# One-pass normalisation of the latent rows, their scaling divided between VectorE and ScalarE, and weight low parts divided between GpSimd and VectorE

**Trace summary.** The page is one execution under the profiler, slowest core; times in us unless marked ns, Lnnn a source line. Parts: engine busy times, 40 slices in busy tenths (PEclk is TensorE's granted clock), DMA queues, the critical chain, the costliest instruction groups (busy, mean ns, idle before and its releaser), DMA issues. The chain is left out here.

```text
span 1459.9 us, 25250 instructions
## 1 busy us (share of the span) xinstructions
PE 1390.5 (95%) x8758; PEld 1134.9 (78%) x8758; DVE 851.5 (58%) x1429; ACT 794.5 (54%) x1229; POOL 848.2 (58%) x731
## 2 busy tenths in 40 slices
PE   4899999999999999999999999999998789999998
PEld 2478888888788888888888888888887467766664
DVE  7355656566556566655665666656554256657554
ACT  1346656666556666656665666656655312346652
POOL 3457767777667777676777777767765425110002
PEclk9999999999999999999999999999999899899999
DMA  5666675667576676656677666766767380369994
GB/s 194 224 108 125 115 138 103 125 120 132 114 129 116 111 132 110 142 101 131 111 130 122 120 127 123 130 122 108 141 104 158 112 308 17 130 218 368 352 363 154
DMA packets 115221, 218.46 MB, mean 150 GB/s; under 512 B 13312, under 2 KB 49152, under 8 KB 108928
## 3 DMA queue, kind: packets, MB, share of 16 engines
q1 hardware_dynamic: 111920, 209.00, 63.7%
q0 software_dynamic: 1280, 4.20, 0.9%
q10 hardware_dynamic: 1872, 3.41, 0.6%
HBM read 132.67 MB, written 16.78 MB: 102 GB/s over the span
## 5 line engine op out<-in xcount | busy, mean ns | idle before, releaser
L593 POOL TENSOR_TENSOR p_parts<-probs,p_parts 128x512 fp32r<-128x512 f32 x256 | 343.4, 1361 | 247.1 <-ACT p_parts L652 247.0
L652 ACT ACTIVATE p_parts<-probs 128x512 fp32r<-128x512 f32 x256 | 147.7, 625 | 243.8 <-PE banks L902 235.0
L760 DVE TENSOR_TENSOR probs<-banks,probs 128x1024 f32<-128x1024 f32 x128 | 156.7, 1224 | 159.5 <-ACT probs L660 159.5
L701 ACT ACTIVATE probs<-probs 128x1024 f32<-128x1024 f32 x128 | 135.9, 1062 | 151.3 <-POOL probs L600 151.0
L854 PE MATMUL banks<-wv_hi,x_hi 128*128 128x512 f32 x512 | 207.8, 406 | 4.6 <-PEq L170 4.6
L855 PE MATMUL banks<-wv_lo,x_hi 128*128 128x512 f32 x512 | 202.4, 395 | 0.0
L869 PE MATMUL banks<-x_hi,wk_hi 128*128 128x512 f32 x512 | 201.9, 394 | 0.0
L856 PE MATMUL banks<-wv_hi,x_lo 128*128 128x512 f32 x512 | 201.4, 393 | 0.0
L898 PE MATMUL banks<-p_parts,v_hi 128*65 128x128 f32 x1024 | 192.9, 224 | 8.2 <-POOL p_parts L593 8.2
L871 PE MATMUL banks<-x_hi,wk_lo 128*128 128x512 f32 x512 | 199.5, 390 | 0.0
L870 PE MATMUL banks<-x_lo,wk_hi 128*128 128x512 f32 x512 | 199.3, 389 | 0.0
(11 more groups left out here) (283 smaller groups left out, 2701.0 us busy)
## 6 DMA issues: line engine op xcount, KB each, us to landing
queries<-q_scratch SPq DMA_DIRECT2D x256, 128.0 KB, 6.0
keys<-wo_room SPq DMA_DIRECT2D x128, 256.0 KB, 5.6
keys<-turned_odd SPq DMA_DIRECT2D x128, 256.0 KB, 5.6
row_room<-in_ctx SPq DMA_DIRECT2D x64, 256.0 KB, 6.2
wo_room<-in_down SPq DMA_DIRECT2D x10, 1024.0 KB, 7.2
wo<-in_gate SPq DMA_DIRECT2D x8, 1024.0 KB, 8.3
gate_raw<-in_up SPq DMA_DIRECT2D x8, 1024.0 KB, 9.8
up_raw<-in_gate SPq DMA_DIRECT2D x7, 1024.0 KB, 9.3
```

What stands on the lines that cost most here:

```text
L593: nc.gpsimd.tensor_tensor(p_parts[:, 1, j, :], probs[:, pair % 2, j, :], p_parts[:, 0, j, :].bitcast(F32), ALU.subtract).then_inc(p_lo_rea ...
L760: nc.vector.tensor_tensor(mine, ps_s[:, :, :, 0, :].rearrange("p j i n -> p (j i) n"), mine, ALU.add).then_inc(s_taken, 1)
```

**Old kernel.**

| what | before |
|---|---|
| time, median of 3 | 1460.37 us (1459.29 to 1460.53) |
| the profiled execution | 1461.61 us, span 1459.9 us |
| busy share of the span: TensorE, VectorE, ScalarE, GpSimd | 95%, 58%, 54%, 58% |
| `prepare`: first matmul of the queries, first matmul of `attend` | 23.81 us, 60.78 us |

**Reference program.**

```python
def _layernorm(x, axis=-1, eps=1e-05):
    m = jnp.mean(x, axis=axis, keepdims=True)
    v = jnp.var(x, axis=axis, keepdims=True)
    return (x - m) / jnp.sqrt(v + eps)
...
def layer_norm(x, g, b):                      # EPS = 1e-05
    mu = jnp.mean(x, axis=-1, keepdims=True)
    var = jnp.mean(jnp.square(x - mu), axis=-1, keepdims=True)
    return (x - mu) * jax.lax.rsqrt(var + EPS) * g + b
...
lat = layer_norm(latents, ln_lat_g, ln_lat_b)   # latents = _layernorm(x)
ctx = layer_norm(context, ln_ctx_g, ln_ctx_b)
q = (lat @ Wq).reshape(b, n, HEADS, DHEAD).transpose(0, 2, 1, 3)
kv = ctx @ Wkv
...
x = x + attention(q, k, v)
x = x + linear_attention(_layernorm(x))
x = x + experts(_layernorm(x))
```

**Change tried.** The second pass over the latents is left out: the variance of the normalised rows is worked out as v * rstd * rstd, a second power gives its factor, and the rows are normalised once, with the product of both factors. The variances of the context tiles move ahead of the latents' scaling. VectorE scales batches 0 and 1, ScalarE batches 2 and 3, ahead of its weight pieces. Low parts of the even weight pieces stay on GpSimd, those of the odd ones go to VectorE, with a semaphore for each of the two raw buffers.

```diff
--- before.py
+++ after.py
@@ -183,6 +183,8 @@
         mean_var = sb("a_mean_var", [P, BATCH, 2])
         var_eps = sb("a_var_eps", [P, BATCH])
         rstd = sb("a_rstd", [P, BATCH])
+        rstd_again = sb("a_rstd_again", [P, BATCH])
+        scale = sb("a_scale", [P, BATCH])
         lat_t = sb("lat_t", [P, KT, TOKENS])
         ones = sb("ones", [P, ROW_TILES, HEADS, 1])
         q_stage = sb("q_stage", [P, 2, BATCH, 2, QUERIES], F32R)
@@ -194,7 +196,7 @@
         wq_landed = sem("a_wq_landed")
         raw_landed = [sem(f"a_raw_landed{i}") for i in range(2)]
         raw_hi = sem("a_raw_hi")
-        raw_lo = sem("a_raw_lo")
+        raw_lo = [sem(f"a_raw_lo{i}") for i in range(2)]
         const_ready = sem("a_const_ready")
         ones_ready = sem("a_ones_ready")
         dve_step = sem("a_dve_step")
@@ -235,7 +237,7 @@
 
             def load_piece(n):
                 if n >= 2:
-                    sp.wait_ge(raw_lo, n - 1)
+                    sp.wait_ge(raw_lo[n % 2], n // 2)
                 w, k = pieces[n]
                 sp.dma_start(w_raw[:, n % 2], d[w][k * P:(k + 1) * P, :]).then_inc(raw_landed[n % 2], 16)
 
@@ -260,26 +262,25 @@
             nc.gpsimd.affine_select(out=keep["ident"][:], in_=keep["ident"][:], compare_op=ALU.not_equal, fill=1.0,
                                     base=0, pattern=[[-1, P]], channel_multiplier=1).then_inc(const_ready, 1)
 
-            def latent_power(r):
+            def latent_power(r, out):
                 pool.wait_ge(var_ready, r + 1)
-                nc.gpsimd.tensor_tensor(rstd[:], var_eps[:], keep["minus_half"][:, 0:BATCH], ALU.pow).then_inc(rstd_ready, 1)
+                nc.gpsimd.tensor_tensor(out, var_eps[:], keep["minus_half"][:, 0:BATCH], ALU.pow).then_inc(rstd_ready, 1)
 
             def weights_low(n):
                 pool.wait_ge(raw_hi, n + 1)
                 nc.gpsimd.tensor_tensor(piece("lo", n), w_raw[:, n % 2], piece("hi", n).bitcast(F32),
-                                        ALU.subtract).then_inc(raw_lo, 1)
-
-            latent_power(0)
-            latent_power(1)
+                                        ALU.subtract).then_inc(raw_lo[0], 1)
+
+            latent_power(0, rstd[:])
+            latent_power(1, rstd_again[:])
             for i in range(ROW_TILES):
                 row_tile_power(nc, rows, pool, i, i)
             weights_low(0)
-            weights_low(1)
             for i in range(ROW_TILES):
                 row_tile_low(nc, rows, pool, i, 0, i)
-                weights_low(i + 2)
-            for n in range(ROW_TILES + 2, len(pieces)):
-                weights_low(n)
+                if i % 2 == 0:
+                    weights_low(i + 2)
+            weights_low(6)
             for i in (ROW_TILES, ROW_TILES + 1):
                 row_tile_power(nc, rows, pool, i, i - ROW_TILES)
 
@@ -298,6 +299,13 @@
             act.wait_ge(const_ready, 4)
 
             nc.scalar.activation(keep["v_hi"][:, :, :, DHEAD:DHEAD + 1], ones[:], ACT.Copy).then_inc(ones_ready, 1)
+            act.wait_ge(small_landed, 16 * 4)
+            for b in range(BATCH // 2, BATCH):
+                act.wait_ge(tr_ready, b + 1)
+                for t in range(KT):
+                    out = nc.scalar.activation(lat_t[:, t, b * P:(b + 1) * P], ps[:, b, t * P:(t + 1) * P], ACT.Identity,
+                                               bias=lat_b[:, t:t + 1], scale=lat_g[:, t:t + 1])
+                out.then_inc(lat_ready, 1)
             weights_high(0)
             weights_high(1)
             for m in range(PAIRS):
@@ -319,50 +327,54 @@
 
 
 
-            def latent_variances(r):
-                for b in range(BATCH):
-                    if r == 0:
-                        dve.wait_ge(x_landed[b], 16)
-                    stat = nc.vector.bn_stats(stats[:, b, :], x_in[:, b, :])
-                link(stat)
-                for b in range(BATCH):
-                    stat = nc.vector.bn_aggr(mean_var[:, b, :], stats[:, b, :])
-                link(stat)
-                nc.vector.tensor_scalar(var_eps[:], mean_var[:, :, 1], EPS, None, ALU.add).then_inc(var_ready, 1)
-
-            def latent_norm(r):
-                dve.wait_ge(rstd_ready, r + 1)
-                for b in range(BATCH):
-                    nc.vector.tensor_scalar(x_in[:, b, :], x_in[:, b, :], mean_var[:, b, 0:1],
-                                            rstd[:, b:b + 1], ALU.subtract, ALU.mult).then_inc(norm_ready, 1)
-
-            latent_variances(0)
+            def weights_low(n):
+                dve.wait_ge(raw_hi, n + 1)
+                nc.vector.tensor_tensor(piece("lo", n), w_raw[:, n % 2], piece("hi", n).bitcast(F32),
+                                        ALU.subtract).then_inc(raw_lo[1], 1)
+
+            for b in range(BATCH):
+                dve.wait_ge(x_landed[b], 16)
+                stat = nc.vector.bn_stats(stats[:, b, :], x_in[:, b, :])
+            link(stat)
+            for b in range(BATCH):
+                stat = nc.vector.bn_aggr(mean_var[:, b, :], stats[:, b, :])
+            link(stat)
+            nc.vector.tensor_scalar(var_eps[:], mean_var[:, :, 1], EPS, None, ALU.add).then_inc(var_ready, 1)
             for i in range(2):
                 measure_row_tile(nc, rows, dve, i, i, 1)
-            latent_norm(0)
-            dve.wait_ge(norm_ready, BATCH)
-            latent_variances(1)
+
+            dve.wait_ge(rstd_ready, 1)
+            link(nc.vector.tensor_tensor(scale[:], mean_var[:, :, 1], rstd[:], ALU.mult))
+            link(nc.vector.tensor_tensor(scale[:], scale[:], rstd[:], ALU.mult))
+            nc.vector.tensor_scalar(var_eps[:], scale[:], EPS, None, ALU.add).then_inc(var_ready, 1)
             for i in range(2, ROW_TILES):
                 measure_row_tile(nc, rows, dve, i, i, 1)
-            latent_norm(1)
+            dve.wait_ge(rstd_ready, 2)
+            link(nc.vector.tensor_tensor(scale[:], rstd[:], rstd_again[:], ALU.mult))
+            for b in range(BATCH):
+                nc.vector.tensor_scalar(x_in[:, b, :], x_in[:, b, :], mean_var[:, b, 0:1],
+                                        scale[:, b:b + 1], ALU.subtract, ALU.mult).then_inc(norm_ready, 1)
+            for i in range(ROW_TILES):
+                dve.wait_ge(rows["stats_ready"], i + 1)
+                row_tile_variance(nc, rows, dve, i, i)
             dve.wait_ge(small_landed, 16 * 4)
-            for b in range(BATCH):
+            for b in range(BATCH // 2):
                 dve.wait_ge(tr_ready, b + 1)
                 for t in range(KT):
                     out = nc.vector.tensor_scalar(lat_t[:, t, b * P:(b + 1) * P], ps[:, b, t * P:(t + 1) * P],
                                                   lat_g[:, t:t + 1], lat_b[:, t:t + 1], ALU.mult, ALU.add)
                 out.then_inc(lat_ready, 1)
             for i in range(ROW_TILES):
-                dve.wait_ge(rows["stats_ready"], i + 1)
-                row_tile_variance(nc, rows, dve, i, i)
-            for i in range(ROW_TILES):
                 normalise_row_tile(nc, rows, dve, i, i)
+            weights_low(1)
             for m in range(PAIRS):
                 dve.wait_ge(q_hi, m + 1)
                 nc.vector.tensor_tensor(q_stage[:, m % 2, :, 1, :], by_batch(m), q_stage[:, m % 2, :, 0, :].bitcast(F32),
                                         ALU.subtract).then_inc(q_lo, 1)
                 if m < ROW_TILES:
                     scale_row_tile(nc, rows, dve, m, m)
+                if m in (1, 3, 5):
+                    weights_low(m + 2)
                 if m in (5, 6):
                     measure_row_tile(nc, rows, dve, m - 1, m - 1 - ROW_TILES, 2)
             for i in (ROW_TILES, ROW_TILES + 1):
@@ -373,7 +385,7 @@
         def _(pe):
             pe.wait_ge(const_ready, 4)
             for b in range(BATCH):
-                pe.wait_ge(norm_ready, BATCH + b + 1)
+                pe.wait_ge(norm_ready, b + 1)
                 for t in range(KT):
                     tr = nc.tensor.transpose(ps[:, b, t * P:(t + 1) * P], x_in[:, b, t * P:(t + 1) * P], keep["ident"][:])
                 tr.then_inc(tr_ready, 1)
```

**Outcome.** Run time stayed within half a per cent, down by 0.35%.

Before and after were timed in 20 runs each: the changed kernel took 1457.22 us in the median (1449.51 to 1460.20), the kernel before 1461.81 us (1457.65 to 1468.27). The ratio is 0.9965, with a 95% interval of 0.9952 to 0.9977: faster, by 3.4 to 7.0 us. The profiled execution has a span of 1455.9 us, 4.0 less than the one of before.

What follows compares the result with a forecast made beforehand. Behind the first 60 us TensorE is busy nearly all the time, so only the first stage's end can move. Queries 4.4 us sooner less 1.0 given back make 3.4 us: 1457.0 us, range 1455.3 to 1459.2.

Steps and rivals of the forecast that it cites:

- The start of the queries: First stage, first query matmul: about 4.4 us sooner, near 19.4 us, by one normalisation and one measurement fewer.
- ScalarE's help: Scaling of the transposed latents: ScalarE does eight of sixteen tiles beside VectorE, counted as only 0.5 us of gain.
- The last weight piece: End of the first stage: its high part, at 55.57 us before, about 4 us sooner as its buffer frees sooner.
- What is given back at the end of the stage: Behind the last high part: VectorE's low part in line with query low parts and measurements, up to 1.4 us, 1.0 net.
- The danger named: Query loop: VectorE's in-order low parts hold up query parts, taking back 4.2 of 4.4 us, 1.4 more at the end; 1461.6 us.

**Why the prediction came out right, and which step did not hold.**

**The main cause.** The kernel is faster because the latents are measured and normalised once instead of twice, on the path for which TensorE's first matmul waits. That pass alone, put into the kernel before, moved the start of the second stage from 60.78 to 54.48 us and measured a ratio of 0.9975 (0.9956 to 0.9994); two passes more, four in all, measured 1.0080 (1.0064 to 1.0096). The shared weight low parts alone measured 0.9998 (0.9981 to 1.0015), and the change without them 0.9953 (0.9937 to 0.9969): they give nothing that these runs show. ScalarE's half of the scaling has a part too: the change without it measured 1.0001 (0.9985 to 1.0016), for a reason that stays open (below).

**The time.** 1457.0 us was forecast, within 1455.3 to 1459.2; 1457.22 us was measured. The gain was forecast as 3.4 us; the ratio 0.9965 of 1460 us is 5.1 us, with 3.4 at the lower end of its interval.

**The start of the queries** was to come 4.4 us sooner, from a normalisation of 1.90 us and a measurement of 2.47 us left out, less 0.5 us of small operations, plus 0.5 us by ScalarE's help. It came 4.64 us sooner, and 4.89 counted from the first power on the latents (10.88 us behind it, 15.77 before), since the inputs landed 0.25 us later in this execution. This step held. The credit to ScalarE within it is doubtful: with VectorE scaling all tiles, and the context variances behind, the queries start 10.81 us behind the first power; with VectorE scaling all and the variances ahead of it, 11.90 us.

**The last weight piece is the step that failed.** By the prediction the last of the eight weight pieces decides the end of the first stage; its high part was to come 4 us sooner, as its buffer comes free sooner when VectorE, quicker than GpSimd, makes the low part of the piece before it in that buffer. The timeline of before, then of after, shows that low part and the issue of the last load:

```profile
47.34 2.35 POOL L269 TENSOR_TENSOR wk_lo<-w_raw,wk_hi 128x1024 fp32r<-128x1024 f32 x1
...
49.72 0.33 SPq L240 DMA_DIRECT2D w_raw<-in_wk  x1
```

```profile
42.01 1.46 DVE L332 TENSOR_TENSOR wk_lo<-w_raw,wk_hi 128x1024 fp32r<-128x1024 f32 x1 [1.65 <-ACT wk_hi L291]
...
43.39 0.68 DVE L372 TENSOR_TENSOR q_stage<-a_ps,q_stage 128x512 fp32r<-128x512 f32 x1
...
44.10 0.34 SPq L254 DMA_DIRECT2D q_scratch<-q_stage  x1
...
44.48 0.43 SPq L242 DMA_DIRECT2D w_raw<-in_wk  x1
```

Counted from the first query high part (30.38 us before, 24.60 after), the buffer did come free a little sooner, after 18.87 us instead of 19.31. But the load did not go out with it: it was issued after 19.88 us, against 19.34 before. Before, the load waited for the buffer alone (49.69, then 49.72 us). Now the buffer was free at 43.47 us, and SyncE first had to store query parts whose low part VectorE made behind the weight piece. One round of the loop over the pairs, with the like low part in it, grew in the same way from 4.21 us (38.58 to 42.79) to 4.97 (32.82 to 37.79).

Yet the high part came 6.41 us sooner, not 4. That is the 4.64 us of the earlier start, 1.13 us of a shorter first query pass (5.40 against 6.53 us), and 0.63 us because the load landed faster (4.68 us against 5.85) than it was issued late. The last two are luck as far as the runs show: the same first query pass took 5.21 to 6.74 us over the eight kernels' profiled executions, 6.50 in the change without the shared low parts, and the loop behind it 23.60 to 25.19 us in the four kernels with all low parts on GpSimd.

**What is given back at the end of the stage** was put at up to 1.4 us, 1.0 of it net. It is 1.25 us: from the last high part to the next stage's first matmul 6.46 us instead of 5.21, and 6.45 to 6.46 us in every kernel with the last low part on VectorE against 5.20 to 5.27 us in those with it on GpSimd. That term held.

**A loss that was not in the sum.** At the first matmul of the second stage the lead is 5.16 us, more than the 3.4 forecast; at the seventh it is 3.87 us. TensorE had stood idle for 4.85 us, and was then granted half its clock for some 5 us, against some 3 us behind 4.65 us before. The length of the idle time does not explain it: with the shared low parts alone TensorE stood idle for 5.00 us, and the first to the seventh matmul took 10.11 us, against 9.81 before and 11.10 with the change. So the sum came out by two errors against each other, in part by luck: a last weight piece 2.4 us earlier than reckoned, and 1.3 us lost at a lower clock.

**The danger named, VectorE's low parts holding up the queries,** did not turn the result: the loop's rounds that grew were followed by rounds that waited for a load in any case, and the stretch from the first query high part to the last weight high part was no longer, 24.56 us against 25.19.

**What stays open.** The change with ScalarE's half put back on VectorE, alone or with the order of the context variances, starts the second stage at 56.52 and 56.08 us, yet measured 1.0001 (0.9985 to 1.0016) and 1.0004 (0.9985 to 1.0023), against 0.9965 for the change, whose second stage starts 0.90 and 0.46 us sooner. The one pass alone is thus enough for a gain, but beside the shared low parts it needed ScalarE's half to be measurable, by more than the trace accounts for. A mean granted clock lower by about 0.002 goes with these kernels and with the change, which has it and is faster all the same; why it is lower was not tried, and ScalarE's half was not tried on two passes.

**What to carry to other kernels.**

A wait that every later stage inherits can be worth its full length, also when it lasts 6 us in 1460: two added passes of 6.2 us cost 11.5 us. Find it as the first matmul's releaser, and follow the lead to the next stage's start and beyond, as a lead of 4.26 us there left no measurable gain in one kernel. Moving work to a quicker engine did not pay here, as that engine had the next link of the chain in its queue. When a gain is smaller than the scatter of the runs, let the trace of each part alone say where the lead is won and lost, and the timed runs whether it survives.

**What the runs showed of the hardware.**

VectorE's work on a tile can be held up while GpSimd works on others. The first lines are GpSimd's and VectorE's subtractions in the changed kernel, which overlapped; the next is VectorE's alone, in the changed kernel with the scaling all on VectorE again, ahead of the context variances:

```profile
20.14 2.35 POOL L271 TENSOR_TENSOR wv_lo<-w_raw,wv_hi 128x1024 fp32r<-128x1024 f32 x1 [3.16 <-ACT wv_hi L291]
21.04 2.53 DVE L332 TENSOR_TENSOR wv_lo<-w_raw,wv_hi 128x1024 fp32r<-128x1024 f32 x1 [0.99 <-ACT wv_hi L291]
```

```profile
23.51 1.21 DVE L325 TENSOR_TENSOR wv_lo<-w_raw,wv_hi 128x1024 fp32r<-128x1024 f32 x1
```

The same instruction took 2.53 us beside GpSimd and 1.21 us alone; it ended at 23.57 us, 1.08 us behind GpSimd's end at 22.49. So it seems to have waited for GpSimd and then run in its normal time. The four normalisations of context tiles, in the kernel before and in the changed one, show the same, with GpSimd busy beside them in the first; there three took 0.54 to 0.55 us each and the fourth, which began 0.32 us behind GpSimd's subtraction, 2.41 us:

```profile
24.78 4.25 DVE L126 TENSOR_SCALAR row_room<-row_room,mean_var,rstd 128x512 f32<-128x512 f32 x4
```

```profile
18.13 1.92 DVE L126 TENSOR_SCALAR row_room<-row_room,mean_var,rstd 128x512 f32<-128x512 f32 x4
```

The Trainium skill, "SBUF — State Buffer", section "Who interferes with whom", says that the two engines share one pair of ports, which the first to issue holds for its whole instruction, and that a two-input VectorE operation contends with GpSimd's reads; the rows of the two subtractions agree.

TensorE's idle turns are priced twice, once in waiting and sometimes again in clock. At the same turn of the attention loop, before and after, the eight matmuls of queries with keys behind an idle time took 1.21 and 2.07 us:

```profile
386.72 1.21 PE L838 MATMUL banks<-queries,keys 128*128 128x256 f32 x8 [3.17 <-issue]
```

```profile
383.07 2.07 PE L850 MATMUL banks<-queries,keys 128*128 128x256 f32 x8 [3.65 <-issue]
```

The granted clock was 0.98 for the matmuls of before (386.7 to 388 us) and then 0.50 (388 to 390), and 0.50 from the start after the change (383.05 to 387). Over 360 to 460 us it was 0.98 before and 0.97 after. The Trainium skill, "TensorE: Matmul & The Clock Gate", section "What's actually happening", says that the low rate is the default, which activity lifts, and that the number of slow matmuls varies from run to run; the 0.50 granted behind the idle time agrees. Such turns may go some way to the scatter of about 10 us among runs of one kernel. In the eight profiled executions the unchanged code from the seventh matmul of the second stage to the first of the third took 1097.9 to 1103.7 us; the two kernels that were granted 1.00 over both 360 to 460 and 560 to 660 us took 1097.9 and 1098.1, the kernel before, with 0.98 in both, 1103.7.
